# A selective-scan tower on one core: a seventh state finished on VectorE, a layer norm's shift on ScalarE, and side stages at other places

**Trace summary.** One profiled execution on the slowest core, in us unless ns is written; L12 is line 12 of the kernel. 1 busy time (PEld: TensorE's weight loads), 2 busy tenths in 40 slices (PEclk: granted clock), 3 DMA queues, 4 the chain that ended last, 5 costly groups with the idle time before them and its releaser, 6 DMA issues.

```text
span 2110.3 us, 32543 instructions
## 1 busy us (share of the span) xinstructions
PE 1414.9 (67%) x11694; PEld 666.6 (32%) x11694; DVE 1700.2 (81%) x1339; ACT 1392.2 (66%) x1809; POOL 1673.5 (79%) x789
## 2 busy tenths in 40 slices
PE   5374667586766667586675767666775866676765
PEld 3141124242333324242242424333242422133243
DVE  2588988888988897888988898888988889888802
ACT  3485557786586766776677775867667865667623
POOL 0489998977989797997889788897889979987810
PEclk8585558786797777786787867967687877577765
DMA  1734533434424442443423343244333533332100
GB/s 71 183 78 122 135 88 76 114 92 102 101 68 120 101 114 60 116 107 92 112 63 109 93 112 97 62 120 99 86 100 105 123 82 87 82 80 63 46 1 6
DMA packets 66846, 193.32 MB, mean 92 GB/s; under 512 B 14448, under 2 KB 22640, under 8 KB 66416
## 3 DMA queue, kind: packets, MB, share of 16 engines
q1 hardware_dynamic: 66672, 191.09, 35.9%
HBM read 172.96 MB, written 13.84 MB: 89 GB/s over the span
## 4 chain that ended last, share of the span: by engine, by line
PE 29%; DVE 23%; POOL 18%; ACT 14%; issue 14%; DMA 1%; DVEq 0%; POOLq 0%; SPq 0%; ACTq 0%
PE ps L1089 29%; DVE xs L1063 11%; POOL wz L563 9%; POOL m L570 6%; DVE ps L1054 5%; ACT m L816 3%; ACT a L807 2%; ACT L615 1%; DVE ps L1063 1%; ACT ln L617 1%; POOL room L381 1%; POOL room L377 1%; POOL a_last L544 1%; POOL room L372 1%; DVE room L894 1%
## 5 line engine op out<-in xcount | busy, mean ns | idle before, releaser
L563 POOL TENSOR_TENSOR wz<-xs,Ct 128x1024 f32<-128x1024 f32 x336 | 731.6, 2177 | 229.4 <-DVE xs L1063 204.0
L570 POOL TENSOR_TENSOR m<-m,wz 128x1024 f32<-128x1024 f32 x336 | 807.6, 2404 | 34.7 <-ACT m L816 4.5
L1063 DVE TENSOR_TENSOR_SCAN xs<-a,ps 128x1024 f32<-128x1024 f32 x336 | 767.6, 2284 | 71.8 <-ACT a L807 41.1
L816 ACT ACTIVATE m<-dsum_t,eps_col,Ahalf 128x1024 f32<-128x1024 f32 x384 | 474.6, 1236 | 294.5 <-PE ps L1089 287.2
L1054 DVE TENSOR_TENSOR ps<-ps,Bt 128x1024 f32<-128x1024 f32 x384 | 472.9, 1232 | 56.3 <-PE ps L1089 36.7
L807 ACT ACTIVATE a<-delta_t,Aneg 128x1008 f32<-128x1008 f32 x384 | 431.0, 1122 | 9.8 <-DMA delta_t<-delta_scratch 9.6
L1089 PE MATMUL ps<-m,pack 128*32 128x256 f32 x3072 | 315.2, 500 | 122.8 <-POOL m L570 113.2
L1089 PE MATMUL ps<-wz,pack 128*32 128x256 f32 x2688 | 283.0, 503 | 76.7 <-POOL wz L563 76.7
L1089 PE MATMUL ps<-du,pack 32*128 32x512 f32 x512 | 193.7, 841 | 143.3 <-DVE ps L1054 115.1
L1089 PE MATMUL ps<-room,pack 128*32 128x260 f32 (+5 forms) x1050 | 226.1, 525 | 74.9 <-DVE room L894 30.0
L1089 PEld LDWEIGHTS ps<-m,pack 128*32 128x32 f32 x3072 | 82.6, 127 | 316.5 <-POOL m L570 190.9
(11 more groups left out here) (190 smaller groups left out, 1571.5 us busy)
## 6 DMA issues: line engine op xcount, KB each, us to landing
delta_t<-delta_scratch SPq DMA_DIRECT2D x128, 520.0 KB, 4.7
dsum_t<-dsum_scratch SPq DMA_DIRECT2D x128, 520.0 KB, 6.3
Bt<-bc_scratch SPq DMA_DIRECT2D x24, 520.0 KB, 7.9
Ct<-bc_scratch SPq DMA_DIRECT2D x24, 520.0 KB, 7.9
room<-x_dram SPq DMA_DIRECT2D x16, 512.0 KB, 6.4
delta_scratch<-room SPq DMA_DIRECT2D x8, 520.0 KB, 3.9
dsum_scratch<-room SPq DMA_DIRECT2D x8, 520.0 KB, 3.1
bc_scratch<-room SPq DMA_DIRECT2D x8, 390.0 KB, 3.0
```

The lines of the kernel that those rows point to most:

```text
L563: pool.tensor_tensor(img(wz[:, p, :], GRID), img(xs[:, p, :], GRID), head(Ct[:, ip, n % NG, :]), ALU.mult).then_inc(s["w_done"], 1)
L570: pool.tensor_tensor(m[:, n % 3, :], m[:, n % 3, :], wz[:, p, :], ALU.mult)\
L816: act.activation(img(m[:, n % 3, :], GRID), head(dsum_t[:, g % 2, :]), ACT.Tanh, scale=Ahalf[:, n:n + 1], bias=eps_col[:, 3:4]).then_inc(s ...
L1063: dve.tensor_tensor_scan(to, a[:, p, :, :].rearrange("p e l -> p (e l)"), flat(psX), 0.0, ALU.mult, ALU.add).then_inc(s["x_done"], 1)
```

**Starting point.**

| what | before |
|---|---|
| median of 3 runs | 2110.61 us (2107.92 to 2111.41) |
| profiled execution, its time / its span | 2112.12 / 2110.3 us |
| VectorE (DVE) busy | 1700.2 us, 81% |
| GpSimd (POOL) busy | 1673.5 us, 79% |
| TensorE (PE) busy | 1414.9 us, 67% |
| ScalarE (ACT) busy | 1392.2 us, 66% |
| granted TensorE clock, mean | 0.739 |

**Computes.**

```python
h = _ln(_ln(x, ln1_g, ln1_b), mln_g, mln_b)
xr = h @ w_in
xm, res = (xr[..., :DIN], xr[..., DIN:])
...
delta = jax.nn.softplus(dt @ w_dt + b_dt)
...
dA = jnp.einsum('bld,dn->bldn', delta, A)
dB_u = jnp.einsum('bld,bld,bln->bldn', delta, u, Bm)
shifted = jnp.pad(dA[:, 1:], ((0, 0), (1, 1), (0, 0), (0, 0)))[:, 1:]
dA_cumsum = jnp.exp(jnp.cumsum(shifted[:, ::-1], axis=1))[:, ::-1]
xs = jnp.cumsum(dB_u * dA_cumsum, axis=1) / (dA_cumsum + 1e-12)
y = jnp.einsum('bldn,bln->bld', xs, Cm)
return y + u * D
```

**Change tried.** VectorE finishes seven states in each block, every seventh, where it finished six, every eighth. The shift of the second layer norm (`mln_b`) is no longer an instruction of VectorE; ScalarE does scale and shift in one activation out of PSUM, into `h2`, and VectorE's product is left in PSUM. `y_last` lies in PSUM where it lay in SBUF. Nearly all side stages have other turns; the order within the three lists is the same.

```diff
--- before.py
+++ after.py
@@ -51,28 +51,28 @@
 TM = BI * GRID
 QM = TM // 4
 ROOM = 7376
-BOTH = (7, 15, 23, 31, 39, 47)
+BOTH = (5, 12, 19, 26, 33, 40, 47)
 ONCE = DST - len(BOTH)
 
 
 
 
-EARLY = """yg:1 tail_U:0 tail_A:2 tail_dBu:3 tail_a:4 tail_ax:2 tail_x:2 tail_z:3 tail_y:9 yg_last:11 proj:13 x1:16
-    hx:13 hx_b:20""".split()
-PRE = """pads:20 turn:19 h_out:22 ln0_c:22 ln0_s:24 ln0_v:22 ln0_r:24 ln0_d:24 ln0_x:21 ln2_c:26 ln2_s:28 ln2_v:30
-    ln2_r:29 ln2_d:30 ln2_a:30 res0:33 res0_t:32 res0_g:33 res1:36 res1_t:35 res1_g:36 cv0_a:38 cv0_b:39
-    cv0_t:40 cv0_u:39 cv1_a:43 cv1_b:43 cv1_t:43 cv1_u:42 v0:45 v0_abs:46 v1:48 v1_abs:47 v_exp:48 v0_rnd:46
-    v0_err:45 v0_log:45 v0_sum:45 v0_du:45 bc0:48 bc0_out:48 v1_rnd:46 v1_err:45 v1_log:48 v1_sum:48
-    v1_du:48 bc1:52 bc1_out:50 dsum:51 d_last:63""".split()
-LATE = """ln3_c:63 ln3_s:64 ln3_v:66 ln3_r:66 ln3_d:66 f0_a:68 f0_b:68 f0_out:70 dft0:72 dft0_out:73 mix0:75
-    mix0_out:76 fc20:78 fc20_out:77 f1_a:78 f1_b:78 f1_out:77 dft1:80 dft1_out:81 mix1:82 mix1_out:84
-    fc21:84 fc21_out:85 idft:85 hA:88 ln4_c:88 ln4_s:89 ln4_v:89 ln4_r:89 ln4_d:90 logits:92 logits_out:91
-    hid0:93 hid0_out:94 route0:96 hid1:94 hid1_out:95 route1:96 hid2:94 hid2_out:95 route2:96 hid3:96
-    hid3_out:95 route3:96 gelu0:95 pair_exp:97 route4:96 route5:96 comb0:100 comb0_out:99 comb1:100
-    comb1_out:102 pick0:100 gate0:102 pick1:100 gate1:104 pick2:106 gate2:107 pick3:109 gate3:108 acc0_a:110
-    acc0_b:113 fin0:113 hid4:117 hid4_out:118 hid5:119 hid5_out:121 hid6:120 hid6_out:121 hid7:122
-    hid7_out:123 gelu1:129 pick4:126 gate4:129 pick5:132 gate5:130 pick6:134 gate6:133 pick7:135 gate7:135
-    acc1_a:139 acc1_b:142 fin1:143 out_turn:143 out_out:143""".split()
+EARLY = """yg:1 tail_U:0 tail_A:2 tail_dBu:2 tail_a:5 tail_ax:2 tail_x:2 tail_z:3 tail_y:11 yg_last:10 proj:13 x1:19
+    hx:12 hx_b:21""".split()
+PRE = """pads:24 turn:19 h_out:22 ln0_c:24 ln0_s:25 ln0_v:26 ln0_r:25 ln0_d:26 ln0_x:25 ln2_c:30 ln2_s:30 ln2_v:31
+    ln2_r:32 ln2_d:33 ln2_a:34 res0:36 res0_t:35 res0_g:36 res1:39 res1_t:37 res1_g:37 cv0_a:42 cv0_b:42
+    cv0_t:40 cv0_u:39 cv1_a:44 cv1_b:44 cv1_t:43 cv1_u:42 v0:45 v0_abs:46 v1:47 v1_abs:49 v_exp:49 v0_rnd:47
+    v0_err:45 v0_log:45 v0_sum:46 v0_du:46 bc0:51 bc0_out:49 v1_rnd:50 v1_err:46 v1_log:46 v1_sum:47
+    v1_du:47 bc1:51 bc1_out:51 dsum:53 d_last:59""".split()
+LATE = """ln3_c:61 ln3_s:64 ln3_v:63 ln3_r:64 ln3_d:64 f0_a:69 f0_b:69 f0_out:67 dft0:70 dft0_out:73 mix0:75
+    mix0_out:76 fc20:76 fc20_out:76 f1_a:77 f1_b:79 f1_out:79 dft1:81 dft1_out:81 mix1:82 mix1_out:83
+    fc21:88 fc21_out:87 idft:88 hA:90 ln4_c:88 ln4_s:90 ln4_v:89 ln4_r:90 ln4_d:90 logits:92 logits_out:91
+    hid0:93 hid0_out:94 route0:102 hid1:97 hid1_out:99 route1:102 hid2:99 hid2_out:101 route2:102 hid3:100
+    hid3_out:101 route3:102 gelu0:101 pair_exp:103 route4:102 route5:102 comb0:106 comb0_out:106 comb1:106
+    comb1_out:109 pick0:109 gate0:110 pick1:109 gate1:111 pick2:113 gate2:112 pick3:115 gate3:116 acc0_a:118
+    acc0_b:121 fin0:123 hid4:123 hid4_out:123 hid5:124 hid5_out:123 hid6:125 hid6_out:124 hid7:127
+    hid7_out:132 gelu1:135 pick4:134 gate4:133 pick5:135 gate5:135 pick6:135 gate6:136 pick7:139 gate7:137
+    acc1_a:140 acc1_b:143 fin1:143 out_turn:143 out_out:143""".split()
 TURNS = [(name, int(turn)) for name, turn in (entry.split(":") for entry in EARLY + PRE + LATE)]
 EARLY, PRE, LATE = ([entry.split(":")[0] for entry in stages] for stages in (EARLY, PRE, LATE))
 STAGES = EARLY + PRE + LATE
@@ -165,13 +165,11 @@
         a_last = sb("a_last", [128, DST, BI])
         dBu_last = sb("dBu_last", [128, DST, BI])
 
-        y_last = sb("y_last", [128, BI])
         yg = sb("yg", [128, T])
         x1 = sb("x1", [128, TH])
         hx = sb("hx", [128, TH])
         ln = sb("ln", [128, 3 * TH])
         ln_c, ln_sq, ln_r = (ln[:, k * TH:(k + 1) * TH] for k in range(3))
-        ln_y = ln_sq
         outT = ln[0:L, 0:2 * BANK].rearrange("p (e h c) -> p e h c", e=HI, h=2)
         bias, bias_rest = ln[0:96, 0:BANK], ln[0:64, TH:TH + BANK]
 
@@ -232,6 +230,7 @@
         psDU, psX, psY, side = ps[:, 0:2, :], ps[:, 2:4, :], ps[:, 4:6, :], ps[:, 6:8, :]
 
         psY4 = psY.rearrange("p b (q c) -> p (b q) c", c=QM)
+        y_last = side[:, 1, 0:BI]
 
         def two(t2d, c=Q):
             return t2d.rearrange("p (b c) -> p b c", c=c)
@@ -634,6 +633,14 @@
             ln("ln3", "post", 0, 1)
             ln("ln4", "post", 1, 0)
 
+            def mln_out(b, p):
+                act.wait_ge(s["pre_scaled"], b + 1)
+                act.activation(h2[:, :, DCONV - 1:].rearrange("p (b e) l -> p b e l", b=2),
+                               side[:, :, 0:Q].rearrange("p b (e l) -> p b e l", l=L), ACT.Identity,
+                               scale=w("mln_g"), bias=w("mln_b")).then_inc(s["pre_done"], 1)
+
+            work["ln2_a"] = mln_out
+
             def h_out(b, p):
                 act.wait_ge(s["h_turned"], b + 1)
                 if not isinstance(b, int) or b >= 2:
@@ -886,15 +893,9 @@
             def mln_scale(b, p):
                 dve.wait_ge(s["pre_rstd"], b * 3 + 3)
                 dve.wait_ge(s["pre_copied"], b * 2 + 2)
-                dve.scalar_tensor_tensor(two(ln_y[:, :]), two(ln_c[:, :]), w("mln_g"), side[:, :, 0:Q], ALU.mult, ALU.mult)\
-                    .then_inc(s["pre_scaled"], 1)
-
-            def mln_shift(b, p):
-                dve.wait_ge(s["pre_scaled"], b + 1)
-                dve.tensor_scalar(h2[:, :, DCONV - 1:], img(ln_y[:, :]), w("mln_b"), None, ALU.add)\
-                    .then_inc(s["pre_done"], 1)
-
-            work |= dict(ln0_d=first_ln, ln2_d=mln_scale, ln2_a=mln_shift)
+                dve.tensor_tensor(side[:, :, 0:Q], two(ln_c[:, :]), side[:, :, 0:Q], ALU.mult).then_inc(s["pre_scaled"], 1)
+
+            work |= dict(ln0_d=first_ln, ln2_d=mln_scale)
 
             def late_ln(name, idx, to):
                 def scale(b, p):
```

**Forecast.** Neither elementwise engine is full, so time is the load of VectorE and GpSimd plus waits between them. VectorE's -0.5 us and dsum's 2 to 3 us give about 3 us a block, some 24 over eight: 2087 us, range 2066 to 2112.

**Effect.** Run time went up by 1.3%.

| | before | after |
|---|---|---|
| median | 2111.01 us | 2139.55 us (2134.0 to 2145.28) |
| ratio | 1 | 1.0126 (1.0105 to 1.0147) |
| span of the profiled execution | 2110.3 us | 2132.2 us |

A forecast was written before the change was run, and what follows sets the result against it.

The forecast's parts named there:

- VectorE's load is nearly unchanged, GpSimd loses 4.6 us a block: Elementwise engines, per block: VectorE's load changes by about -0.5 us; GpSimd loses one state, 2.18 + 2.40 = 4.6 us.
- about -0.5 us: VectorE's forecast load change per block: about 2.7 us taken over, slightly more given back by shift and tiny product.
- The shift costs VectorE far more than it should, and the tiny product too: VectorE: shift cost 1.93 us and goes to ScalarE; product with y_last, 1.08 us, should fall to a few tenths.
- The `dsum` scan will wait 2 to 3 us less: VectorE's scan, waiting 3.9 us each for GpSimd, gains 2 to 3 us by standing later, its source earlier.
- The other new turns: New places of side stages besides dsum: the scan was said to matter most; the others got no term.
- Nothing for GpSimd's 4.6 us beyond letting VectorE keep its gain: GpSimd's saved state, 4.6 us per block, counted as no gain except that VectorE keeps its own.
- The way to the other side: Each VectorE-finished state costs a 4.3 us pause plus VectorE's 2.7; with poorly placed stages about 2128 us; slower 0.16.

**Why the prediction was wrong.**

**The main cause.** What decides is how the list of states that VectorE finishes fits the turns of the side stages, and the new pair of the two fits worse than the old: 2139.55 us against 2111.01. With only the list of seven states changed the kernel took 2228.05 us, 5.4% more than before; with six states and the same work, but five of them two steps earlier, 2169.34 us, 2.6% more. With the old six left alone and state 27 added it took 2122.02 us, only 0.25% more. So it is not the number of states that costs but where they fall. The new turns repair most of the new list's loss, from 5.3% to the measured 1.3%, but with the old six states the same new turns cost 2.8%.

Two such places are shown in the traces. While VectorE finished state 15, GpSimd ran the softplus instructions whose result VectorE's `dsum` scan needs, and the scan waited 3.9 us for them; with state 15 back on GpSimd that wait was 8.9 us under the new list and 8.1 us with the five states moved. Of the 5 us more under the new list, 2.3 are GpSimd's product that now stands in the chain, and 2.7 are work of VectorE that used to fill the time. And while VectorE finished state 31, GpSimd ran out of work, so that the small instructions of the router (the choice of experts) behind it took 0.29 us each; with state 31 back on GpSimd, four of them took 41.1 us in all, where they had taken 9.2.

What is left in the changed kernel is VectorE's waiting, since its work is about the same: a block takes 250.0 us against 245.6. The largest part that the trace shows is the wait for TensorE at the start of a block, 21.2 us over five blocks against 8.3. It is 8.5 and 9.1 us (4.3 and 4.0 before) where the loop starts anew, because TensorE's last stages now end together with VectorE's last state. It belongs to the new turns: with them and the six old states it was 8.8 and 9.1 us, with the old turns and seven states 4.0 and 4.6. That it makes up 13 of the 22 us lost in these blocks is read from the traces; no run put TensorE's last stages back alone.

**"VectorE's load is nearly unchanged, GpSimd loses 4.6 us a block": right.** VectorE was busy 1703.4 us against 1700.2, 0.4 us more a block, GpSimd 1637.9 against 1673.5. The "about -0.5 us" for VectorE doesn't come out of the prediction's own terms, though: 2.7 us taken over, against 1.93 and some 0.9 given back, is -0.1.

**"The shift costs VectorE far more than it should, and the tiny product too": right on the work, wrong on the time.** In the changed kernel the tiny product took 186 ns where it had taken 1082, and the shift was gone. With these two alone VectorE's busy time fell by 24.6 us, and the kernel took 2112.64 us against 2112.91, ratio 0.9998. VectorE waited for the decay `a` instead, 54.3 us against 32.8 in the 1700 us looked at. The step that failed is that the saving was counted in full and what the moved work does on ScalarE was put at nothing. At the old turns the new activation stands ahead of the next decay, waits 0.86 us for VectorE's product and takes 0.79 us, and the decay is ready 2.0 us after that product where it had been ready after 0.3. At the place of the tiny product the decay was ready no sooner than before. In the changed kernel the activation stands behind the decay, and VectorE waits only 0.4 us there; so at the new turns this loss is smaller, and how much of the saving is kept there isn't shown.

**"The `dsum` scan will wait 2 to 3 us less": wrong; this term of the sum, 20 of the 24 us forecast, was 0.** Its wait was 3.9 us before and 3.9 us after. The step that failed looked at the new turns of the scan and of its sources alone, and not at what the new list puts between them on GpSimd: with state 15 a GpSimd state, one of its products (2.3 us) stands in the chain that the scan waits for. In the changed kernel with the six old states, state 15 back on VectorE, no product stands there and the scan waited only 1.7 us: there the term is what was forecast, though that kernel as a whole was 2.8% slower than the one before. The new turns were worth 5.0 us a block (8.9 to 3.9) against the new list with old turns.

**The other new turns were put at nothing: wrong.** The forecast said that the scan matters most among the new places and gave the others no term. They brought the waits for TensorE at the block starts, 13 us in five blocks.

**"Nothing for GpSimd's 4.6 us beyond letting VectorE keep its gain": right that it is no gain, wrong that it has no price.** With state 27 added, GpSimd worked 35.7 us less and waited 41 us more. In the changed kernel it skips state 5, arrives early at state 6 and waits 3.8 us, since TensorE has a stage of 7.73 us ahead of the sum that frees the buffer; its waits for TensorE were 75.3 us in 1700, where they had been 23.7.

**The way to the other side** assumed a pause of 4.3 us for each such state, which with 2.7 us of VectorE less 4.6 us of GpSimd makes 2.4 us a block, 19 us over eight blocks. Its direction came true, its mechanism did not: the added state 27 cost about 5 us in all (0.25%), while moving five states and adding none cost 2.6%. That its 2128 us lies nearer to the measured 2139.55 than the forecast does is luck.

**Left open.** The parts don't add (seven states +5.4%, new places with the shift and six states +2.8%, both together +1.3%), so the 28 us can't be shared out among them. TensorE's granted clock is not separated from this either: in the profiled executions it was 0.739 before, 0.733 and 0.735 in the two kernels that lost nothing or 0.25%, and 0.716 to 0.722 in all that were slower by 1.3% or more, the changed kernel among them. Whether it is a part of the loss or comes of it, no run shows. It was not tried whether seven states have places that beat the six.

**VectorE and GpSimd beside each other.** The shift on VectorE took 491 ns in the stretch before GpSimd's loop and 2410 ns in the median of the kernel before; the tiny product, once an operand lay in PSUM, took 186 ns in place of 1082; and a router instruction with both operands in SBUF took 0.29 us with GpSimd idle and 2.19 us beside its product. The Trainium skill, "SBUF — State Buffer", section "SBUF: two separate sides", says that the two engines share a pair of SBUF ports as an exclusive lock, which a GpSimd instruction, or a VectorE instruction with two SBUF inputs or in a two-port mode, holds for its whole length while the other waits. These traces agree, though they don't show in which mode the shift ran. It makes such work look dear in the busy time, and moving it away is still no gain where the engine then waits.

**What to carry to other kernels.**

When engines take turns through two or three buffers, a step freed on one of them is a slot that other stages live on: count which stage runs in it before it is moved, and try the list and the places of stages together, since each alone can cost several times what both cost. A saving in busy time counts only up to the next wait on the same engine: read in the timeline what that instruction's successor waits for, and see that the moved work doesn't stand ahead of just that on the engine that takes it over. A forecast of a wait must take in everything that the same change puts into the releasing engine's queue.

**What the runs showed that was not expected.**

- The parts interact more strongly than they act: +5.41% for the list alone, and 0.9998 for the shift alone, in a change that measures +1.26%.
- The shift's duration depends on whether GpSimd happens to run beside it: its median was 2410 ns before and 492 ns with five states moved two steps earlier, where the kernel as a whole was slower.
- GpSimd's second product took 4.36 us in place of 2.36 while VectorE's `dsum` scan ran beside it, in the kernel before as well as with the seven states alone.

```profile
889.73 4.36 POOL L570 TENSOR_TENSOR m<-m,wz 128x1024 f32<-128x1024 f32 x1
```
